# A DLRM tower on one core: ScalarE makes three instead of two of ten one-hot pieces, and GpSimd's scratch writes move

## The diff under test

For tables of 10 chunks ScalarE makes three one-hot pieces instead of two, and VectorE's second instruction four instead of five. ScalarE's last step (Relu) takes all its pieces of a table in one instruction, with one semaphore step, once all their distances are made. GpSimd's scratch write follows the second and fourth gather of each quad, from the first quad on, instead of every gather from quad 10 on.

```diff
-    BY_ACT = [2] * FP
+    BY_ACT = [2 if chunks == min(CH) else 3 for chunks in CH]
...
-    FIRST_PAUSED = 10
...
-                    sp.wait_ge(last_hot_ready, sum(BY_ACT[:k - TABLES + 1]))
+                    sp.wait_ge(last_hot_ready, k - TABLES + 1)
...
-                    if n >= FIRST_PAUSED:
+                    if x % 2 == 1:
                         if pauses:
                             pool.wait_ge(paused, pauses)
                         pool.memset(pause[:, :], 0.0).then_inc(paused, 1)
...
-                                pe.wait_ge(last_hot_ready, sum(BY_ACT[:k]) + c - own + 1)
+                                pe.wait_ge(last_hot_ready, k + 1)
...
-                for x, c in enumerate(chunks):
-                    act.wait_ge(distance_ready, sum(BY_ACT[:k]) + x + 1)
-                    act.activation(hot[:, k % 2, c, :], hot[:, k % 2, c, :], ACT.Relu, bias=1.0, scale=-1.0
-                                   ).then_inc(last_hot_ready, 1)
+                act.wait_ge(distance_ready, sum(BY_ACT[:k + 1]))
+                last = hot[:, k % 2, chunks[0]:CH[k], :]
+                act.activation(last, last, ACT.Relu, bias=1.0, scale=-1.0).then_inc(last_hot_ready, 1)
```

## The program it belongs to

```python
e = jnp.stack([tbl_0[ids[:, 0]], ..., tbl_26[ids[:, 26]]], axis=1)   # (512, 27, 128)
interactions = jnp.einsum('bnd,bmd->bnm', e, e)
z = interactions[:, i, j]                # upper triangle, 351 values
h = jnp.concatenate([z, dense_ctx], axis=1)
h = jnp.maximum(h @ W_top1 + b_top1, 0.0)
h = jnp.maximum(h @ W_top2 + b_top2, 0.0)
y = h @ W_top3
```

## Baseline

| what | value |
|---|---|
| time, median of 3 runs (lowest to highest) | 122.56 us (120.72 to 123.2) |
| the profiled execution: its time, its span | 120.91 us, 118.9 us |
| granted TensorE clock, mean | 0.984 |
| busy: PE, DVE, ACT, POOL | 105.0, 77.7, 65.3, 76.4 us |
| VectorE busy between 31 and 66 us | 35.00 of 35.00 us |
| ScalarE busy between 31 and 66 us | 26.62 of 35.00 us |
| TensorE busy between 31 and 66 us | 30.63 of 35.00 us |
| chain that ended last: DVE, PE, DMA, issue | 41%, 27%, 14%, 11% |
| gathers: time from issue to landing, median | 3.7 us (2.8 us between 86 and 101 us) |
| ScalarE's idle time before its copies of picked rows (L495), most of it waiting for the picks | 12.8 us |

### Profiler output for the unedited kernel

One profiled execution on the slowest core, in us unless ns is written; L12 is line 12 of the kernel. 1 busy time (PEld: TensorE's weight loads), 2 busy tenths in 40 slices (PEclk: granted clock), 3 DMA queues, 4 the chain that ended last, 5 costly groups with the idle time before them and its releaser, 6 DMA issues.

```text
span 118.9 us, 2480 instructions
## 1 busy us (share of the span) xinstructions
PE 105.0 (88%) x1016; PEld 86.8 (73%) x1016; DVE 77.7 (65%) x67; ACT 65.3 (55%) x106; POOL 76.4 (64%) x92
## 2 busy tenths in 40 slices
PE   4949999999996989888988989979299899998993
PEld 4927877777765867656676779978297798997890
DVE  3299999999999999999999506346222114621030
ACT  5079899999999395959494034554103021412021
POOL 2078778778778686878778888888888800005000
PEclk9995899999999999999999999999999999999999
DMA  1994768689897857599911111436757520033100
GB/s 51 299 369 157 291 206 247 234 251 210 283 238 207 268 149 228 168 256 386 282 44 44 44 44 50 152 90 111 214 99 216 104 49 0 6 133 71 31 0 1
DMA packets 15103, 18.67 MB, mean 157 GB/s; under 512 B 8767, under 2 KB 10905, under 8 KB 14964
## 3 DMA queue, kind: packets, MB, share of 16 engines
q1 hardware_dynamic: 12932, 14.20, 39.7%
q0 software_dynamic: 2016, 4.06, 12.6%
q10 hardware_dynamic: 144, 0.26, 0.8%
HBM read 16.74 MB, written 1.77 MB: 156 GB/s over the span
## 4 chain that ended last, share of the span: by engine, by line
DVE 41%; PE 27%; DMA 14%; issue 11%; SPq 2%; ACT 2%; ACTq 0%; DVEq 0%
DVE hot L432 29%; DVE parts L437 12%; PE psH L347 6%; PE psG L332 6%; DMA pair_blocks<-gram 5%; PE psH L377 5%; DMA zT<-pair_blocks 5%; DMA pick_ids<-in_picked_ids 4%; PE psG L315 4%; PE psG L359 3%; PE psH L390 2%; ACT gram L526 2%; SPq L170 1%; PE psT L295 1%; SPq L162 1%
## 5 line engine op out<-in xcount | busy, mean ns | idle before, releaser
L273 POOL DMA_INDIRECT rows<-in_tbl,ids_sb x60 | 65.4, 1090 | 19.7 <-issue 14.9
L315 PE MATMUL psG<-hot,parts 128*128 128x512 f32 x216 | 56.2, 410 | 6.2 <-DVE hot L432 4.9
L315 PEld LDWEIGHTS psG<-hot,parts 128*128 128x128 f32 x216 | 39.8, 193 | 19.2 <-DVE hot L432 9.6
L432 DVE TENSOR_TENSOR hot<-pick_ids,psH 128x1536 fp32r<-128x1536 int32 (+1 forms) x24 | 47.3, 2011 | 3.4 <-DMA pick_ids<-in_picked_ids 3.4
L437 DVE TENSOR_TENSOR parts<-table,parts 128x1024 fp32r<-128x1024 f32 (+1 forms) x12 | 16.2, 1348 | 0.0
L514 ACT ACTIVATE hot<-pick_ids,row_no 128x512 fp32r<-128x512 int32 x24 | 16.2, 729 | 0.0
L495 ACT COPY ET<-psG 128x512 f32<-128x512 f32 x12 | 7.9, 656 | 12.8 <-PE psG L315 12.7
L445 DVE COPY gram<-psG 128x432 f32<-128x432 f32 x8 | 7.3, 911 | 10.9 <-PE psG L332 10.3
L332 PEld LDWEIGHTS psG<-ET 128*52 128x52 f32 x512 | 12.9, 127 | 1.9 <-DVE ET L422 1.2
L332 PE MATMUL psG<-ET 128*52 128x54 f32 x512 | 13.3, 212 | 1.0 <-DVE ET L422 0.6
L518 ACT ACTIVATE hot<-hot 128x512 fp32r<-128x512 f32 x24 | 13.8, 628 | 0.0
(11 more groups left out here) (27 smaller groups left out, 46.8 us busy)
## 6 DMA issues: line engine op xcount, KB each, us to landing
table<-in_tbl SPq DMA_DIRECT2D x6, 640.0 KB, 5.5
table<-in_tbl SPq DMA_DIRECT2D x6, 512.0 KB, 5.4
pick_ids<-in_picked_ids SPq DMA_DIRECT2D x11, 256.0 KB, 4.5
pair_blocks<-gram SPq DMA_DIRECT2D x8, 216.0 KB, 2.6
w_sb<-in_w SPq DMA_DIRECT2D x1, 1024.0 KB, 8.0
rows<-in_tbl,ids_sb POOLq DMA_INDIRECT x60, 3.7
w_sb<-in_w SPq DMA_DIRECT2D x1, 512.0 KB, 9.5
zT<-pair_blocks SPq DMA_DIRECT2D x7, 63.0 KB
```

What stands on the lines that cost most here:

```text
L273: pool.indirect_dma_start(out=rows[:, n % RING, x, :], out_offset=None, in_=gathered_tables[f], in_offset=bass.IndirectOffsetOnAxis(ap=ids ...
L315: last = pe.matmul(psP[:, k % 2, :], parts[:, k % 2, x, c, :], hot[:, k % 2, c, :], start=x == 0 and c == 0, stop=x == 1 and c == CH[k] - 1)
L432: dve.tensor_tensor(hot[:, k % 2, first:end, :], pick_ids[:, k % TABLES, :].unsqueeze(1).to_broadcast(shape), numbers.unsqueeze(2).to_broa ...
```

## A guess before measuring

VectorE was taken to bound the kernel until about 70 us. 3 us gained in the table part less about 2 us waiting for gathers, net 0.9 us (0.8%); from 122.56 us it predicted 121.5 us, range 119.6 to 123.4.

## Measured

Change in run time: +0.74%.

| what | before | after |
|---|---|---|
| time, median of 31 runs each (lowest to highest) | 121.0 us (119.65 to 124.4) | 121.34 us (120.93 to 123.62) |
| ratio after to before, 95% interval | | 1.0074 [1.0055, 1.0093] |
| profiled execution: its time, its span | 120.91, 118.9 us | 120.84, 118.6 us |
| start of the last tile's pair products | 100.15 us | 99.95 us |
| first, 39th and last gather start | 6.30, 62.29, 93.77 us | 6.03, 67.58, 96.19 us |

The ratio compares only the executions within 1.5% of each kernel's fastest, 19 of 31 before and 30 of 31 after; over all 31 the means are 121.45 and 121.49 us. By the ratio the change costs 0.7%; nothing here shows a gain.

The account below looks back on a forecast made before the run.

Parts of the forecast that it names:

- way to a much slower end: Early writes cost full 0.39 + 0.16 us each, last gather lands near 103.5 us, time 126 us; slower by over 2%: 0.12.
- The picks: One-hot part of six large tables: one 512-wide piece less gives VectorE 0.53 us each, 3.2 us; TensorE follows by about 3.
- ScalarE kept up: Large tables: ScalarE takes on some 0.9 us each, waits 1.2 to 2 us there for TensorE, so nearly keeps up.
- The merged step: ScalarE's last step for all its pieces in one instruction: neutral for the small tables.
- The delay of the gathers: GpSimd: 18 writes behind the first 38 gathers start the 39th 4.5 us later, the last at 95.5 instead of 93.77 us.
- Which wait sets the end: Last tile: last quad lands at 98.3 us, products start near 99.2 instead of 100.15; about 2 us lost waiting for gathers.
- stopped by the third tile's rows near 78 us: Third batch tile: its gathers, some 3.7 us later, already stop TensorE near 78 us.

## Review

### Why the forecast had the wrong sign

**What the forecast said.** The move of a one-hot piece from VectorE to ScalarE gives 3 us in the table part, until about 70 us; the 18 scratch writes of GpSimd behind the first 38 gathers delay the gathers by 0.25 us each, so that TensorE waits for rows and about 2 us are lost again; net 0.9 us gained, or 0.8%. Measured was a ratio of 1.0074 [1.0055, 1.0093], slower. The forecast time, 121.5 us, lies beside the 121.34 us measured, but that is luck: the kernel before came out at 121.0 us over 31 runs instead of the 122.56 us that the forecast started from, and the difference, which was the question, went the other way. (By its own sum, 122.56 less 0.9, the forecast time would be 121.66 us. And its way to a much slower end, every early write at 0.39 + 0.16 us, gives a last gather at 62.29 + 9.9 + 28.75 = 100.9 us and not 103.5.)

**The main cause of the measured outcome.** The one-hot part saves about 3 us, and the late gathers take it back. With the one-hot part alone the kernel ran at 0.9714 [0.9613, 0.9814] of the time before; with the new places of the writes alone at 1.003 [0.9939, 1.0122]; with both at 1.0074. In the changed kernel TensorE waits 3.5 us for gathered rows at the third tile's last two quads (groups of three or four gathers), and again, until 84.49 us, at the quad in front of the first MLP; taking only the 18 writes behind the first 38 gathers out of it gave 0.9765 [0.9631, 0.99], no wait for rows, and the last tile's products 2.56 us earlier (97.39 instead of 99.95 us; the kernel before starts them at 100.15 us).

**The picks: right.** Forecast 0.53 us for each of six large tables; VectorE's instruction fell from 2810 to 2277 ns, and the transposes behind the picks start 3.5 us earlier (66.17 instead of 69.65 us), of which 0.3 us is an earlier start of the first table. ScalarE kept up: TensorE waited 0.4 us in all for its pieces, though ScalarE was busy for 26.84 of the 27 us from 35 to 62 us. The merged step was neutral for the small tables, 4.46 us each in both kernels.

**The delay of the gathers: mis-sized, and near only by luck.** This is the step that failed. The forecast took the length of each gather as before and added 0.25 us for each write: 4.5 us at the 39th gather. But a gather that starts while VectorE subtracts the high part from the table gets longer by nearly what is left of the subtraction, and ends 0.82 us after it; nearly all others take 0.95 us. So the gathers keep step with VectorE, and the change altered both cadences. VectorE's period for a large table went from 5.80 to 5.26 us. Four gathers with two writes take 2 x 1.25 + 2 x 1.50 = 5.5 us: that fits into the old period and not into the new one. In the changed kernel therefore only three gathers, instead of four, start in each period from one large table's subtraction to the next, and one starts in the first 0.32 us of each of the six subtractions and takes 1.98 to 2.23 us. In the kernel before five met them 0.55 us in (1.75 us), and with the one-hot part alone five took only 1.22 us.

Counted from each kernel's own first gather, the 39th starts this much later:

| kernel | first to 39th gather | time of the first 38 gathers above 0.95 us each, summed |
|---|---|---|
| before | 55.99 us | 8.3 us |
| before, with the new places of the writes | 56.23 us | 4.2 us |
| one-hot part alone | 53.32 us | 5.6 us |
| changed kernel | 61.55 us | 9.6 us |

The same 18 early writes cost 0.24 us with VectorE's old period and 8.2 us with the new one. Of these 8.2 us, 18 x 0.25 = 4.5 us are the writes themselves and 4.0 us the longer gathers, less a few tenths of rounding. The one-hot part alone, for which the forecast had no term here, brought the 39th gather 2.7 us forward. The two misses, 2.7 us the one way and 3.7 us the other, nearly cancel: the forecast had 4.5 us over the kernel before, it was 5.6, and the last gather started at 96.19 us instead of 95.5.

The check of this reading is the changed kernel with the same number of writes, 28, but the early ones all in the small tables: the last gather started at 89.29 us, where the reading, worked out with these durations, had put it at 89.2, and the kernel ran at 0.9845 [0.973, 0.9959] of the time before. In the small tables a write mostly stands where a gather would have been held anyway: from the first gather to the 39th this kernel took 54.58 us, so there the 18 writes cost 1.3 us instead of 8.2.

The Trainium skill has this as a rule (SBUF — State Buffer, "Who interferes with whom"): a VectorE instruction with two SBUF inputs contends with a GpSimd instruction that reads SBUF, "not with one that only writes it". The traces agree on both halves: gathers, which read their row numbers from SBUF, were held to 2.2 us, while a scratch write issued in the middle of the subtraction took its usual 0.38 us.

**Which wait sets the end: one step off.** The forecast let the last quad decide (landed at 98.3 us, the last tile's products at 99.2). It saw TensorE stopped by the third tile's rows near 78 us, and so it was (78.36 us), but gave that no price and had TensorE ready for the last quads near 95.6 us; it got there at 98.16 us. The chain of the changed kernel turns at the quad in front of the first MLP: its last gather starts at 81.04 us, takes 3.41 us to land instead of the 2.8 assumed, TensorE gets on at 84.49 us, and nearly everything up to 98.3 us is TensorE's own work. The last quad adds only 0.26 us. The products start at 99.95 us, 0.2 us before those of the kernel before and not the forecast 0.95, and the changed kernel's gathers had themselves started 0.27 us earlier. At this point nothing is left of the gain.

**What stays open.** The traces show where the 3 us went, but not why the ratio lies 0.7% (0.9 us) on the slower side. The two profiled executions differ by 0.07 us (120.91 and 120.84). The profiled one of the kernel before took longer than 14 of its 31 timed executions; that of the changed kernel took less than all 31 of its own, whose median is 121.34 us. What the typical execution of either does otherwise, no trace shows.

### What to carry to other kernels

An engine with spare time can still be on the path through its last piece of work: before speeding up the bottleneck, ask when each other engine's last delivery lands and how much room is left (here 2 us: the last rows were there near 93.77 + 2.8 = 96.6 us and wanted at 98.60). A wait between two engines of nearly equal cadence depends on where the one meets the other, so a changed period on one changes durations on the other; read the lengths of single instructions, not their mean, and ask whether what one engine does in each period still fits after the change. And two changes whose single effects are -2.9% and +0.3% need not add: together they gave +0.7%.

### What the runs showed of the hardware that was not expected

TensorE's clock cost time in some executions and not in others with the same wait. The stretches by engine (busy time and count of PE, PEld, DVE, ACT, POOL, then granted clock, DMA share, GB/s), in the kernel with the one-hot part alone, around the first MLP:

```profile
79.90:82.40 2.50, 0.00 (x0) 0.03 (x1) 0.69 (x1) 0.41 (x1) 2.19 (x3) 1.00 0.66 170
82.40:87.80 5.40, 5.39 (x34) 5.40 (x35) 0.61 (x2) 0.00 (x0) 4.74 (x9) 0.68 0.64 163
```

and in the changed kernel with its 18 early writes moved to the small tables:

```profile
79.70:82.20 2.50, 0.00 (x1) 0.03 (x1) 0.69 (x1) 0.39 (x1) 2.16 (x3) 1.00 0.63 162
82.20:86.00 3.80, 3.80 (x34) 3.80 (x35) 0.61 (x2) 0.00 (x0) 3.21 (x4) 1.00 0.66 152
```

After the same idle 2.5 us the first layer ran at a mean granted clock of 0.68 and took 5.4 us in the one, at full clock (2.4 GHz) and 3.8 us in the other. The executions of these two kernels spread over 3.1 us (116.64 to 119.76) and 1.4 us (117.8 to 119.23); how much of that is the clock, these two traces do not show. In the changed kernel the clock fell too (0.67 between 79.4 and 84.5 us, products of the third tile in 4.89 instead of 3.32 us), behind its two waits for rows, but the next rows, issued at 81.04 us, landed 3.41 us later, and TensorE waited for them until 84.49 us all the same, so that fall set nothing.
